# Softmax batches of nine units for twelve, and dot products split every five units, in a graph-attention layer

## Chip, cores and metric

The kernel runs on one core of a Trainium2 chip. The metric is the device time of one execution in microseconds (us). All times below come from the profile of the kernel before, or from its timed runs.

## The reference

A single-head graph-attention layer over 100,000 nodes of width 128 and 50,000 edges sorted by destination, then a residual and a layer norm:

```python
z_node = x @ Wn.T;  z_edge = edge_attr @ We.T
logits = z_node[src] @ a_src + z_node[dst] @ a_dst + z_edge @ a_e
e = leaky_relu(logits, 0.2)
ex = exp(e - segment_max(e, dst)[dst])
alpha = ex / segment_sum(ex, dst)[dst]
h = segment_sum(alpha[:, None] * z_node[src], dst)
out = layernorm(x + h)
```

## The kernel before

Nodes are taken in tiles of 128. Three tiles are a group, and each group has two windows of 128 edges. A unit is two groups: six tiles and four windows. There are 131 units (`NU`); the last has two tiles and two windows. A prologue on all engines finds the windows, computes the edges' part of the score, and checks that the input is regular. After it, each engine runs a loop over steps t, written out when the program is built, and semaphores tie the engines together. What is told here is the loop for regular inputs, the one that runs.

In step t, unit t enters and older units leave:

- POOL gathers the source rows of each window (`gather`, L381): four indirect DMAs for each unit, into a ring of `GR` = 4 units. The gather of unit u waits until TensorE has transposed unit u-4.
- PE (TensorE) transposes the gathered rows of unit t (`pe_src`, L770), projects those of unit t-1 (`pe_project`, L785), and then, if unit t-1 is the last of a sub-batch, runs `pe_b` (L850) for all units of that sub-batch: 8 small matmuls for each unit, which carry each node's dot product to its edges, into `row_bank`. Then it aggregates an old unit (`pe_agg`, L965 and L970). PE's `pe_src` of the next step stands behind all that.
- DVE (VectorE) takes, for k from 0 to 5, the dot product of tile k of unit t (`dve_dot`, L803, in place 4k of 24 places), two comparisons that make `match` (L834, at k of 2 and 4), the layer-norm statistics of the unit aggregated in step t-1 (`dve_stats`, L984), and from k = 2 on the four weighted selection matrices of the unit that PE aggregates in step t+1 (`dve_select`, L953). So the first dot of a step is the step's first instruction on DVE. At the end of a step that ends a sub-batch, `dve_split` (L817, L820, L823, L826) splits the sub-batch's dot products into three bf16 parts. These four operations depend each on the one before.
- ACT (ScalarE) moves results out of PSUM (L777, L793, L977), takes the exponential, and normalises four to six tiles in each step (L1039).

A softmax batch is a run of units whose windows are handled together, one window in each partition row. After its last unit c, DVE runs thirteen parts (`dve_rows`, L862 to L925) in steps c+1, c+2 and c+3, at the places of `ROWS_AT`: the sum of the three bf16 parts out of PSUM (L862), the addition (L875), a mask, leaky ReLU, two scans for the maximum, subtraction, two scans for the sum, and, back in columns, a clamp, a reciprocal (L920) and a product (L925). Between them PE makes three transposes and ACT one exponential. The parts L886 to L912 work on 128 elements in each row whatever the batch holds; L862, L875, L916, L920 and L925 work on as many columns as the batch has windows.

The layer norm's inverse deviation is found once for each block of `RB` = 6 units (`dve_rstd`, L995 to L1022, and `act_root`, L1028 and L1030, between its third and fourth part) in step `AGG` + 2 of the block's last unit, which is step 23, 29, 35 and so on.

Batches and sub-batches come from these lines:

```python
for size in [FIRST] + [B] * 9 + [4, 6]:      # L79
    batches.append(range(at, at + size))
for batch in batches:                        # L86
    for a in range(batch[0], batch[-1] + 1, SUB):
        subs.append(range(a, min(a + SUB, batch[-1] + 1)))
for u in batch:                              # L93
    AGG[u] = max(AGG.get(u - 1, -1) + 1, batch[-1] + 4)
```

With `FIRST` = 13 the first unit is aggregated in step 16, and every later unit u in step u+16; `NORM` follows from `AGG` and the blocks. In the first five steps DVE also multiplies and sums chunks of edge attributes (`dve_edges`, L586 and L591), after that step's split.

Of the kernel before, what the change touches and what calls it, by code (L numbers as in the profile page):

```python
# [21 lines left out]
GR = 4  # L22
RR = 3
MR = 8
B = 12
FIRST = 13
SUB = 6
RB = 6
XR = 29
ZR = 16  # L30
# [11 lines left out]
def gnn_layer(nc, x, src, dst, edge, Wn, We, Wa, out):  # L42
# [33 lines left out]

    batches = []
    at = 0
    for size in [FIRST] + [B] * 9 + [4, 6]:  # L79
        batches.append(range(at, at + size))  # L80
        at += size
    assert at == NU
# [3 lines left out]
# [3 lines that stand above are left out]
    sub_of = {u: s for s, units in enumerate(subs) for u in units}  # L89
# [31 lines left out]
    with ctx:  # L121
        def sb(name, shape, dt=fp32):
            return ctx.enter_context(nc.sbuf_tensor(name, shape, dt))
# [106 lines left out]
        match = sb("match", [P, MR, 2, UW * P], bf16)  # L230
        b_node = sb("b_node", [P, 2, SUB * UT])
        b_left = sb("b_left", [P, SUB * UT])
        b_three = sb("b_three", [P, 2, SUB * UT, 3], bf16)
        b_edge = sb("b_edge", [P, FIRST * UW])
# [1239 lines left out]
```

How the kernel before makes its waits and increments, by code:

```python
        def at_least(eng, sem, value):  # L352
            if value > 0:
                eng.wait_ge(sem, value)
# [4 lines left out]
        def x_here(eng, u):  # L360
            if u == TAIL:
                eng.wait_ge(tail_in, 32)
            else:
                eng.wait_ge(x_in[u % XS], 16 * (u // XS + 1))
# [1 line left out]
        def load_x(sp, u):  # L366
            if u == TAIL:
                sp.wait_ge(tail_zero, 1)
                sp.dma_start(x_tail[:, 0, :], x[u * UT * P:u * UT * P + P, :]).then_inc(tail_in, 16)
                sp.dma_start(x_tail[0:LAST, 1, :], x[N - LAST:N, :]).then_inc(tail_in, 16)
                return
            at_least(sp, x_in[u % XS], 16 * (u // XS))
            if u >= XR:
                sp.wait_ge(stored[(u - XR) % XS], 16 * ((u - XR) // XS + 1))
            sp.dma_start(x_ring[:, u % XR, :, :],
                         x[u * UT * P:(u + 1) * UT * P, :].rearrange("(k p) d -> p k d", p=P)
                         ).then_inc(x_in[u % XS], 16)
# [10 lines left out]
        def load_edge(sp, c):  # L388
            if c >= 2:
                sp.wait_ge(edge_v_used, c - 1)
            sp.dma_start(edge_v_in[:, c % 2, :, :],
                         edge_v[:, c * CH:(c + 1) * CH, :]).then_inc(edge_v_arrived[c % 2], 16)
# [1 line left out]
        def prologue_sync(sp):  # L394
# [9 lines left out]
                sp.dma_start(to[0:E].rearrange("(a b) -> a b", a=16), a.rearrange("(a b) -> a b", a=16)  # L404
                             ).then_inc(pads_out, 16)
            sp.wait_ge(pads_set, 2)
            for to, a in ((dst_pad, far), (src_pad, none), (score_pad, none)):
```

## Time and profile before

| | us |
|---|---|
| median of 3 runs (818.22 to 821.28) | 820.35 |
| the profiled execution's own time | 821.91 |
| its span, first to last instruction | 820.1 |
| busy in the span: DVE, PE, ACT, POOL | 726.4, 691.0, 570.6, 540.7 |
| TensorE's mean granted clock, share of full speed | 0.943 |

Times in rows count from the span's start. An engine's busy time is the time in which at least one of its instructions ran. On DVE one instruction starts before the one ahead of it has ended, so the price of an operation there is the distance from its start to the next start rather than its own duration. A bracket at the end of a timeline row gives the idle time ahead of the instruction and what ended it.

### The profile page before, as it was taken

The numbers are of one execution on the slowest core, as the hardware profiler recorded it, in microseconds if no ns is written. First come the engines' busy times: TensorE is split into PE (matmuls) and PEld (weight loads), VectorE is DVE, ScalarE is ACT, GpSimd is POOL, SyncE is SP. The second block draws the span as 40 slices with busy tenths as digits, with TensorE's granted clock in tenths as the row PEclk, the third lists the DMA queues.
The fourth block names the chain that finished last, engine by engine and source line by source line (L and its number), as shares of the span: only waits on it lengthen the run. The fifth ranks groups of instructions, "written<-read, shape, count | busy, mean of one in ns | idle before, by whom it ended". The sixth has DMA issues, their size and how long they took to land.

```text
span 820.1 us, 18768 instructions
## 1 busy us (share of the span) xinstructions
PE 691.0 (84%) x5460; PEld 601.0 (73%) x5460; DVE 726.4 (89%) x3707; ACT 570.6 (70%) x1480; POOL 540.7 (66%) x557
## 2 busy tenths in 40 slices
PE   6954242699998999999999999999999999988992
PEld 5954242588887888788788888888888888777771
DVE  3768293789999799999999999999999999999895
ACT  2212121346888789789889789789789888887677
POOL 3577757777777777777777777777777777750000
PEclk9998566699999899999999999999999999999997
DMA  8786936833788588788789889799788788762336
GB/s 274 229 251 205 254 81 166 232 110 98 197 241 252 165 241 253 208 239 253 221 227 256 225 228 252 220 233 254 217 238 255 209 244 252 212 174 92 97 116 197
DMA packets 246691, 171.54 MB, mean 209 GB/s; under 512 B 16687, under 2 KB 236204, under 8 KB 246556
## 3 DMA queue, kind: packets, MB, share of 16 engines
q1 hardware_dynamic: 228588, 130.66, 55.4%
q0 software_dynamic: 17424, 35.73, 16.9%
q10 hardware_dynamic: 576, 3.93, 1.3%
q8 instruction: 45, 0.74, 0.4%
q14 instruction: 58, 0.48, 0.2%
HBM read 117.88 MB, written 52.79 MB: 208 GB/s over the span
## 4 chain that ended last, share of the span: by engine, by line
DVE 37%; PE 26%; POOL 15%; issue 9%; ACT 6%; DMA 5%; SPq 1%; ACTq 0%; DVEq 0%; POOLq 0%
POOL src_rows L381 13%; PE y_bank L970 11%; DVE select L953 10%; PE y_bank L965 8%; DVE junk L803 7%; DVE bn L984 7%; DVE match L834 4%; ACT x_ring L1039 3%; PE z_bank L785 3%; PE t_bank L770 2%; PE row_bank L850 2%; DMA x_ring<-dst_pad,start 2%; DMA rel_bc<-rel_rows 1%; SPq L375 1%; DVE x_ring L586 1%
## 5 line engine op out<-in xcount | busy, mean ns | idle before, releaser
L381 POOL DMA_INDIRECT src_rows<-in_x,src_cols x522 | 511.6, 980 | 164.7 <-issue 158.5
L970 PEld LDWEIGHTS y_bank<-zs_ring,select 128*128 128x128 f32 x2086 | 275.9, 193 | 69.9 <-issue 1.8
L1039 ACT ACTIVATE x_ring<-x_ring,shift,rstd 128x128 f32<-128x128 f32 x730 | 315.1, 485 | 0.0
L970 PE MATMUL y_bank<-zs_ring,select 128*128 128x128 f32 x2086 | 276.6, 276 | 0.0
L965 PE MATMUL y_bank<-x_ring,ident 128*128 128x384 f32 x520 | 217.6, 500 | 22.5 <-DVE select L953 22.4
L984 DVE BATCH_NORM_STATS2 bn<-x_ring 128x6 f32<-128x128 f32 x780 | 218.3, 283 | 6.4 <-ACT x_ring L977 6.2
L953 DVE TENSOR_SCALAR select<-node_iota,rel_cols,w_cols 128x256 f32<-128x256 f32 x522 | 216.4, 414 | 1.0 <-PE y_bank L970 0.9
L803 DVE CUSTOM_DVE_ANT_0 junk<-x_ring,v_dst_row 128x128 bf16<-128x128 f32 x780 | 214.3, 279 | 2.9 <-issue 1.4
L977 ACT ACTIVATE x_ring<-y_bank 128x384 f32<-128x384 f32 x260 | 126.2, 485 | 103.5 <-PE y_bank L970 102.8
L785 PE MATMUL z_bank<-wn_v,src_t 128*128 128x129 f32 x1044 | 148.8, 289 | 1.1 <-ACT zs_ring L793 1.1
L777 ACT ACTIVATE src_t<-t_bank 128x512 f32<-128x512 f32 x131 | 77.8, 594 | 87.8 <-PE t_bank L770 87.0
L785 PEld LDWEIGHTS z_bank<-wn_v,src_t 128*128 128x128 f32 x1044 | 137.2, 205 | 1.6 <-issue 1.3
L770 PE MATMUL t_bank<-ident,src_rows 128*128 128x128 f32 x522 | 85.1, 288 | 43.8 <-DMA src_rows<-in_x,src_cols 43.7
L834 DVE TENSOR_SCALAR match<-rel_bc,tile_node 128x512 bf16<-128x512 f16 (+1 forms) x262 | 92.1, 351 | 18.7 <-DMA rel_bc<-rel_rows 18.7
L965 PEld LDWEIGHTS y_bank<-x_ring,ident 128*128 128x128 f32 x520 | 79.2, 193 | 29.3 <-issue 25.5
L770 PEld LDWEIGHTS t_bank<-ident,src_rows 128*128 128x128 f32 x522 | 63.6, 148 | 47.3 <-DMA src_rows<-in_x,src_cols 46.6
L793 ACT ACTIVATE zs_ring<-z_bank 128x258 f32<-128x258 f32 x261 | 87.0, 376 | 10.5 <-PE z_bank L785 9.3
L803 DVE DVE_READ_ACCUMULATOR2_ANT b_node<- 128x1 f32 x782 | 61.3, 78 | 0.1
L850 PE MATMUL row_bank<-b_three,match 128*128 128x3 bf16 x1043 | 30.1, 165 | 24.1 <-DVE b_three L826 24.0
L850 PEld LDWEIGHTS row_bank<-b_three,match 128*128 128x128 bf16 x1043 | 28.7, 97 | 28.0 <-DVE b_three L826 27.8
L510 PEld LDWEIGHTS y_bank<-v_edge,src_t 128*128 128x128 f32 x120 | 27.5, 333 | 0.2 <-ACT src_t L558 0.2
L558 ACT ACTIVATE src_t<-t_bank 128x512 f32<-128x512 f32 (+1 forms) x16 | 9.1, 570 | 24.4 <-PE t_bank L498 24.4
(141 smaller groups left out, 319.7 us busy)
## 6 DMA issues: line engine op xcount, KB each, us to landing
x_ring<-in_x SPq DMA_DIRECT2D x130, 384.0 KB
out<-x_ring SPq DMA_DIRECT2D x130, 384.0 KB, 4.0
rel_bc<-rel_rows SPq DMA_DIRECT2D x130, 128.0 KB
x_ring<-in_edge_attr SPq DMA_DIRECT2D x9, 960.0 KB, 5.0
src_rows<-in_x,src_cols POOLq DMA_INDIRECT x522
x_ring<-in_edge_attr ACTq DMA_DIRECT2D x4, 960.0 KB, 5.9
rows_ring<-window_rows SPq DMA_DIRECT2D x9, 48.4 KB
window_rows<-x_ring SPq DMA_DIRECT2D x2, 195.0 KB, 3.7
```

Source lines behind the costliest of these rows:

```text
L381: pool.indirect_dma_start(out=src_rows[:, u % GR, w, :], out_offset=None, in_=x[:, :], in_offset=bass.IndirectOffsetOnAxis(ap=src_cols[:, ...
L770: last = nc.tensor.transpose(t_bank[u % 2][:, w * P:(w + 1) * P], src_rows[:, u % GR, w, :], ident[:, :])
L785: last = nc.tensor.matmul(z_bank[i][:, j * (D + 1):(j + 1) * (D + 1)], src_t[:, u % 2, w * P:(w + 1) * P], wn_v[:, :], start=True, stop=True)
L793: nc.scalar.activation(zs_ring[:, u % ZR, 2 * i:2 * i + 2, :].rearrange("p w d -> p (w d)"), z_bank[i][:, 0:2 * (D + 1)], ACT.Copy).then_i ...
L803: ins = nc.vector.tensor_tensor_reduce(out=junk[:, k, :], in0=x_tiles(u, k).rearrange("p k d -> p (k d)"), in1=v_dst_row[:, :], scale=1.0, ...
L834: ins = nc.vector.tensor_single_scalar(match[:, u % MR, m, 0:n], rel_bc[:, u % RR, 0:n], tile_node[:, m:m + 1], op=ALU.is_equal)
L953: ins = nc.vector.tensor_scalar(select[:, u % 2, w, :], node_iota[:, 1:2 * P + 1], rel_cols[:, g, j:j + 1], w_cols[:, k % 4, at:at + 1], A ...
L965: nc.tensor.matmul(bank[:, 0:group_tiles(u) * D], ident[:, :], x_tiles(u, GT * i, group_tiles(u)).rearrange("p k d -> p (k d)"), start=Tru ...
L970: last = nc.tensor.matmul(bank[:, m * D:(m + 1) * D], select[:, u % 2, 2 * i + j, (m - j) * P:(m - j + 1) * P], zs_ring[:, u % ZR, 2 * i + ...
L977: nc.scalar.activation(x_tiles(u, GT * i, group_tiles(u)).rearrange("p k d -> p (k d)"), y_bank[n % 3][:, 0:group_tiles(u) * D], ACT.Copy) ...
L984: ins = nc.vector.bn_stats(bn6[:, j % 2, UT * (u - blocks[j][0]) + k, :], x_tiles(u, k).rearrange("p k d -> p (k d)"))
L1039: ins = nc.scalar.activation(tile, tile, ACT.Identity, scale=rstd[:, j % 3, at:at + 1], bias=shift[:, j % 3, at:at + 1])
```

## The change

Batches between the first (13 units) and the last two (4 and 6) have nine units in place of twelve, and there are twelve of them in place of nine. Sub-batches have at most five units in place of six: a batch of nine is split 5 and 4, where one of twelve was split 6 and 6; the first batch 5, 5, 3 in place of 6, 6, 1; the last 5 and 1 in place of 6. All else stays as written.

```diff
-B = 12
+B = 9
 FIRST = 13
-SUB = 6
+SUB = 5
...
-    for size in [FIRST] + [B] * 9 + [4, 6]:
+    for size in [FIRST] + [B] * 12 + [4, 6]:
         batches.append(range(at, at + size))
         at += size
     assert at == NU
```

## Rows read from the trace of the kernel before

**Rows 1.** Windows: busy us of each engine, clock, DMA in a twelve-step stretch

```profile
422.30:483.20 60.90, 57.47 (x483) 49.79 (x483) 59.95 (x329) 52.23 (x139) 46.27 (x49) 1.00 0.84 234
```

**Rows 2.** Waits in that stretch: us in total, times, longest

```profile
POOL src_rows L381 <- issue: 14.9, 49, 0.3
...
PE y_bank L965 <- DVE select L953: 2.0, 4, 1.1
```

**Rows 3.** Timeline of DVE: first dots of steps 67, 71, 73 and 76

```profile
422.16 0.29 DVE L803 CUSTOM_DVE_ANT_0 junk<-x_ring,v_dst_row 128x128 bf16<-128x128 f32 x1
...
439.57 0.28 DVE L803 CUSTOM_DVE_ANT_0 junk<-x_ring,v_dst_row 128x128 bf16<-128x128 f32 x1
...
450.99 0.29 DVE L803 CUSTOM_DVE_ANT_0 junk<-x_ring,v_dst_row 128x128 bf16<-128x128 f32 x1
...
467.76 0.28 DVE L803 CUSTOM_DVE_ANT_0 junk<-x_ring,v_dst_row 128x128 bf16<-128x128 f32 x1
```

**Rows 4.** Groups by line and shape on DVE: busy us, mean ns

```profile
L920 DVE RECIPROCAL inv_cols<-sum_cols 128x48 f32<-128x48 f32 x9 | 3.8, 425 | 0.0
...
L862 DVE TENSOR_REDUCE b_edge<-row_bank 128x48 f32<-128x144 f32 x9 | 2.7, 304 | 0.7 <-PE row_bank L850 0.7
...
L920 DVE RECIPROCAL inv_cols<-sum_cols 128x16 f32<-128x16 f32 x1 | 0.2, 223 | 0.0
...
L862 DVE TENSOR_REDUCE b_edge<-row_bank 128x16 f32<-128x48 f32 x1 | 0.2, 196 | 0.0
```

**Rows 5.** Timeline of DVE: splits of 36 and of 24 tiles

```profile
421.29 0.18 DVE L817 CAST b_three<-b_node 128x36 bf16<-128x36 f32 x1
...
715.29 0.18 DVE L817 CAST b_three<-b_node 128x24 bf16<-128x24 f32 x1
...
716.07 0.29 DVE L803 CUSTOM_DVE_ANT_0 junk<-x_ring,v_dst_row 128x128 bf16<-128x128 f32 x1
```

**Rows 6.** Timeline of DVE: its waits between 178 and 274 us, two left out

```profile
178.34 0.29 DVE L984 BATCH_NORM_STATS2 bn<-x_ring 128x6 f32<-128x128 f32 x1 [0.45 <-ACT x_ring L977]
...
268.34 0.31 DVE L862 TENSOR_REDUCE b_edge<-row_bank 128x48 f32<-128x144 f32 x1 [0.74 <-PE row_bank L850]
...
272.06 0.29 DVE L984 BATCH_NORM_STATS2 bn<-x_ring 128x6 f32<-128x128 f32 x1 [2.21 <-ACT x_ring L977]
...
273.94 0.28 DVE L889 TENSOR_TENSOR zt<-row_bank,rows_ring 48x128 f32<-48x128 f32 x1 [1.58 <-PE row_bank L931]
```

**Rows 7.** Timeline of PE: units 36 and 37 wait for gathers

```profile
258.14 0.66 PE L770 MATMUL t_bank<-ident,src_rows 128*128 128x128 f32 x4 [0.76 <-DMA src_rows<-in_x,src_cols]
...
264.66 0.66 PE L770 MATMUL t_bank<-ident,src_rows 128*128 128x128 f32 x4 [1.90 <-DMA src_rows<-in_x,src_cols]
```

**Rows 8.** Windows of 3 us behind that wait; the third number from the end is the clock

```profile
264.00:267.00 3.00, 2.34 (x17) 2.27 (x18) 3.00 (x19) 1.64 (x4) 2.10 (x3) 0.70 1.05 313
267.00:270.00 3.00, 3.00 (x53) 2.39 (x51) 2.08 (x12) 1.15 (x3) 2.38 (x3) 0.50 0.46 126
270.00:273.00 3.00, 3.00 (x17) 2.56 (x16) 0.29 (x1) 1.25 (x3) 2.39 (x3) 0.66 0.18 53
```

**Rows 9.** Waits over the whole span, and one of them in DVE's timeline

```profile
DVE square L1008 <- ACT root L1030: 7.1, 13, 1.0
...
442.88 0.20 DVE L1008 TENSOR_TENSOR square<-root 128x36 f32<-128x36 f32 x1 [0.47 <-ACT root L1030]
```

**Rows 10.** Timelines of DVE, PE and POOL around the first split

```profile
104.59 0.08 DVE L803 DVE_READ_ACCUMULATOR2_ANT b_node<- 128x1 f32 x1
...
111.03 0.20 DVE L817 CAST b_three<-b_node 128x36 bf16<-128x36 f32 x1
...
112.01 1.44 PE L850 MATMUL row_bank<-b_three,match 128*128 128x3 bf16 x48 [17.12 <-DVE b_three L826]
...
103.06 1.04 POOL L381 DMA_INDIRECT src_rows<-in_x,src_cols  x1 [0.30 <-issue]
...
114.68 1.01 POOL L381 DMA_INDIRECT src_rows<-in_x,src_cols  x1 [5.88 <-PE t_bank L770]
```

## The prediction, made before the changed kernel ran

> **What bounds the kernel now.** I read the page first (busy shares and slices), then windows cut at the softmax batches, the waits inside them, and last the timelines of DVE, PE and POOL.
>
> The window of twelve steps [rows 1] shows DVE busy 59.95 of 60.90 us and PE 57.47. The five such stretches between 361 and 665 us take 60.6 to 61.0. Two engines near full leave open which one leads, and the waits decide it [rows 2]: PE waits for DVE's selection matrices, 2.0 us in that stretch, while no wait of DVE for PE stands there at all. So from about 300 us to the end of the unit loop a DVE operation that is added moves everything behind it.
>
> POOL is the second candidate. It has a gap of 0.3 us ahead of each of 49 gathers and no other wait in the stretch [rows 2], so it issues as fast as it can. Yet PE's last wait for a gathered row is at 264.66 us [rows 7]. After that the gathers arrive in time by a few us.
>
> Ahead of that lies another regime. The first gathers are held up by PE, which waits 17.12 us for the first split [rows 10]. From there POOL issues without a pause, and PE and DVE follow it. The last time DVE waits for PE in this regime is 178.34 us [rows 6]. From there it has no idle worth naming until 268 us, where three waits cost it 0.74 + 2.21 + 1.58 = 4.53 us.
>
> The reader should also see what does not move. Every unit u is aggregated in step u+16 with either batch size, since the first batch keeps its 13 units and `AGG` goes on by one from there. The normalisation follows it. The number of steps, the blocks of six and the four gathers of each unit are the same. The edit only adds work inside the steps, and shifts it.
>
> **Batches.** Price of one batch now: steps 67 to 70 hold neither rows, split nor rstd, and take 439.57 - 422.16 = 17.41 us, 4.35 each [rows 3]. Steps 73 to 75 carry one batch's thirteen parts and take 467.76 - 450.99 = 16.77 [rows 3], so a batch of twelve units costs 16.77 - 13.06 = 3.71 us. With nine units only the column-wise parts shrink. From 48 to 16 columns the reciprocal falls from 425 to 223 ns and the reduction from 304 to 196 [rows 4]: 0.31 us for 32 columns, 0.12 for the 12 that go. A batch of nine costs 3.59. All of these batches run after 178.34 us, where DVE is not idle: 12 x 3.59 - 9 x 3.71 = **+9.7 us**. The bounds are 8.5 (a batch at 3.4, if some of the 3.71 is POOL's interference, which the plain steps have too) and 11.1 (no shrinking at all).
>
> **Splits.** Four dependent operations of 36 tiles take from 421.29 to the next dot at 422.16 [rows 3, 5], 0.87 us; of 24 tiles 716.07 - 715.29 = 0.78 [rows 5]. Thirty tiles lie halfway, 0.825. After 178.34 us the kernel before splits 17 times up to unit 120 (14.8 us), the changed one 11 times 30 tiles and 12 times 24 (18.4 us): **+3.6 us**. At the end the last batch is split twice rather than once, at most one more of 0.78: **+0.75**. PE's small matmuls are as many as before, in shorter bursts.
>
> The sum of added DVE work is 14.0 us. [...]
>
> **What comes back.** First, the 4.53 us of idle at 268 to 274. PE had waited 0.76 and 1.90 us for gathers of units 36 and 37 [rows 7], its clock fell to the lower level [rows 8], and DVE then waited for PE. In the changed kernel DVE has done, between 178 us and step 37, two batches and four splits (10.4 us) where it now has one and three (6.3): it comes 4.1 us later, less what the other refunds take off, so 2 us at least. The gathers are no later, so PE's 2.66 us of waiting shrink to 0.7 or nothing, and without the wait I expect no fall of the clock. Bounds 0 and 4.5, taken **-4.0**, nearer to full because the lateness covers most of the wait.
>
> Second, DVE waits for ACT's root 13 times, 7.1 us in all [rows 9]; nine of these, about 0.5 each, lie between 190 and 690 us, each in the rstd step that comes after a run of plain steps in which PE and ACT fall behind DVE. Such runs get shorter with a split every four or five steps, and in every second batch the rstd step falls on the middle step of the rows (batch ends 21, 39, 57 against rstd steps 23, 41, 59), which puts DVE work between the two halves. Bounds 0 and 4.4, taken **-3.0**, nearer to full because both reasons work on most of them.
>
> Third, the start. The first split moves from the end of step 5 to the end of step 4, ahead of the last edge chunk. Today the split starts at 111.03, PE's burst at 112.01, and POOL's blocked gather at 114.68 [rows 10]. In the changed kernel the split can start when step 4's dots end, 104.7; PE's burst, 8 of 48 matmuls shorter, at 105.7, and POOL goes on at about 108.1. But POOL is then stopped one unit earlier: unit 10, today at 103.06, waits until 108.1, and its four gathers take 5 to 6 us, so unit 11 starts at 113.1 to 114.1 in place of 114.68. Behind the split stand the edge chunk and the edge scores, 0.9 us later; POOL asks for these only after unit 11, which covers it. Bounds 0 and -1.5, taken **-1.0**. The split of step 17 falls into DVE's idle time ahead of 178 us and costs nothing; without that cover it would cost 0.8.
>
> The added transposes (three for each of three batches), exponentials and row loads go to PE, ACT and SP. PE has 3.4 us free in twelve steps [rows 1], some 0.4 of which these take for each batch; SP's loads come a batch ahead. I cost them at nothing; without that cover it would be some 1 us.
>
> **Sum.** 9.7 + 3.6 + 0.75 - 4.0 - 3.0 - 1.0 = +6.0 us. On the profiled execution's own 821.91 that is 827.9. This execution lies 1.56 above the median of the runs, so on the median the forecast is 820.35 + 6.0 = **826.4 us**, with its own range from 822 (low batch price, all refunds) to 830.5.
>
> **The rivals.**
> (A) The forecast, chance 0.60.
> (B) Nothing comes back but the start: gathers are late again at some other place and the root waits stay. For it: POOL's pace, 60.9 us for 48 gathers [rows 1, 2], is hardly faster than DVE's. Against: DVE comes later, POOL doesn't. 820.35 + 14.0 - 1.0 = 833.4. Chance 0.14.
> (C) Faster: the gathers set the pace all along and DVE's added work hides behind them. Then only the start (-1.0) and the regained idle (-4.5) count: 814.9. For it: POOL is never blocked [rows 2]. Against: no wait of PE for a gather after 264.66. It decides if PE still waits for gathers after 300 us in the changed kernel. Chance 0.07.
> (D) The clock. Where rows and rstd meet in one step, PE waits for DVE longer than in any step of the stretch now, and a wait of 1.90 us was followed by three windows at 0.70, 0.50 and 0.66 [rows 7, 8]: 3 x (0.30 + 0.50 + 0.34) = 3.4 us of PE's work lost. Six batches meet so. PE has slack for part of it; if half of each loss reaches DVE, 6 x 1.7 = 10.2 us more, 836.6. It decides if PE's work behind such a wait lasts longer than DVE's next two steps. Chance 0.08. The Trainium skill (TensorE: Matmul & The Clock Gate, the section on oscillation) warns of waits that recur each round for this reason; the trace before shows one such fall between 160 us and the tail, the one of [rows 8].
> (E) No change: the added work disappears in idle time that I did not see, and the time stays near 820.4. Against: DVE's idle time is 0.95 us in 60.9 [rows 1]. Chance 0.11.
>
> **Range and chances.** About 0.5%, 4.1 us, is what a measurement of this kernel tells from no change. The forecast lies 2 us above that bound and its refunds are uncertain by 3: of its 0.60 I count 0.38 as slower, 0.21 as no change, 0.01 as faster. With B and D slower, C faster, E the same: slower 0.60, same 0.32, faster 0.08. The range from 819.5 to 834 leaves out C and most of D, and takes in B and E.
>
> **What would show it.** Right: DVE's twelve batches of 36 windows at about 3.6 us and splits at 0.8; DVE's busy time up by some 13 to 14 us; no waits of DVE between 260 and 280 us; steps averaging 5.16 us against 60.9 / 12 = 5.07; fewer root waits; POOL's stop at unit 10, with unit 11 about 1 us earlier. Wrong: waits of PE for gathers after 300 us (C or B), a clock under 1.00 between 300 and 700 us (D), or DVE's busy time up but the span not (E). The step I trust least is the refund at 268 to 274.

## The result, and the profile after

The changed kernel takes 824.53 us (median of 16 runs, 820.13 to 827.86), the kernel before 820.07 (16 runs, 815.90 to 821.72). The ratio is 1.0061, 95% interval 1.0046 to 1.0076: 5.0 us slower, 3.8 to 6.2 (the medians alone are 4.5 apart). It is slower, as the likeliest case of the forecast had it (826.4, own range 822 to 830.5); the interval reaches just below the 0.5% that the forecast took as its bound. One run of all those below, 832.43 us with splits of 5 and 7, counts as slow and stands in no comparison.

The profiled execution is the slowest of the 16, with 827.86 us and a span of 826.1. The first lines of its page and the shares of the chain that ended last:

```profile
span 826.1 us, 18874 instructions
...
PE 696.2 (84%) x5469; PEld 606.0 (73%) x5469; DVE 738.2 (89%) x3773; ACT 572.1 (69%) x1483; POOL 541.8 (66%) x557
...
DVE 45%; PE 23%; POOL 9%; issue 8%; DMA 7%; ACT 5%; SPq 1%; ACTq 0%; DVEq 0%; POOLq 0%
```

DVE's busy time is 11.8 us longer than before (726.4). Next the loop in one window, from DVE's first dot of step 40 to that of step 130, first in the kernel before and then in the changed one. The columns are those of [rows 1]: the stretch, its length, busy us of PE, PEld, DVE, ACT and POOL, clock, DMA share and GB/s.

```profile
285.14:741.94 456.80, 430.74 (x3603) 372.69 (x3604) 449.61 (x2465) 391.74 (x1027) 340.35 (x351) 1.00 0.83 231
```

```profile
280.51:748.80 468.29, 438.67 (x3633) 379.32 (x3631) 460.88 (x2525) 394.89 (x1035) 345.10 (x355) 0.99 0.81 226
```

The reader is to see three things. The changed kernel reaches step 40 4.6 us earlier. It then needs 11.5 us more for ninety steps, 5.20 a step in place of 5.08. Of these 11.5, DVE is busy 11.3: its idle time, 7.4 us in place of 7.2, takes nothing off. And the clock, 1.00 before, is 0.99. DVE's busy time over the whole span, 11.8 us up, is less than the 13 to 14 that the forecast named as a sign.

DVE's groups that answer to [rows 4], its timeline around a split of 30 tiles ([rows 5]), and its wait for the root ([rows 9]) in the changed kernel:

```profile
L920 DVE RECIPROCAL inv_cols<-sum_cols 128x36 f32<-128x36 f32 x12 | 4.2, 349 | 0.0
L862 DVE TENSOR_REDUCE b_edge<-row_bank 128x36 f32<-128x108 f32 x12 | 3.1, 262 | 0.0
```

```profile
353.92 0.18 DVE L817 CAST b_three<-b_node 128x30 bf16<-128x30 f32 x1
354.71 0.32 DVE L803 CUSTOM_DVE_ANT_0 junk<-x_ring,v_dst_row 128x128 bf16<-128x128 f32 x1
```

```profile
DVE square L1008 <- ACT root L1030: 4.8, 7, 1.2
```

A batch lost 0.12 us by its shorter columns, a split of 30 tiles takes 0.79 us, and seven root waits are left of thirteen. Between 260 and 280 us DVE has no wait at all ([rows 6] had three).

The start, answering to [rows 10]:

```profile
106.23 0.20 DVE L817 CAST b_three<-b_node 128x30 bf16<-128x30 f32 x1
```

```profile
107.19 1.23 PE L850 MATMUL row_bank<-b_three,match 128*128 128x3 bf16 x40 [15.94 <-DVE b_three L826]
```

```profile
103.33 0.94 POOL L381 DMA_INDIRECT src_rows<-in_x,src_cols  x1 [0.30 <-issue]
109.64 0.94 POOL L381 DMA_INDIRECT src_rows<-in_x,src_cols  x1 [5.36 <-PE t_bank L770]
...
114.64 0.94 POOL L381 DMA_INDIRECT src_rows<-in_x,src_cols  x1 [0.30 <-PE t_bank L770]
...
120.13 0.94 POOL L759 DMA_INDIRECT x_ring<-score_pad,start  x1 [0.59 <-DMA score_pad<-score_rest]
```

POOL is now stopped at unit 10 (the second row is its first gather), and unit 11 starts at 114.64 (the third row), although this execution came to step 4 1.5 us later than that of before. The last line is a wait that the kernel before doesn't have: POOL asks for the edge scores and they aren't there yet.

One more thing is new, in PE's timeline:

```profile
354.87 1.16 PE L850 MATMUL row_bank<-b_three,match 128*128 128x3 bf16 x40 [1.83 <-DVE b_three L826]
355.88 0.89 PE L965 MATMUL y_bank<-x_ring,ident 128*128 128x384 f32 x2
356.61 1.36 PE L970 MATMUL y_bank<-zs_ring,select 128*128 128x128 f32 x8
357.77 1.49 PE L965 MATMUL y_bank<-x_ring,ident 128*128 128x384 f32 x2
359.05 1.81 PE L970 MATMUL y_bank<-zs_ring,select 128*128 128x128 f32 x8
...
362.67 1.05 PE L970 MATMUL y_bank<-zs_ring,select 128*128 128x128 f32 x8
```

and in windows of 3 us over the same place (the third number from the end is the clock):

```profile
353.00:356.00 3.00, 1.17 (x42) 1.14 (x42) 2.90 (x18) 1.90 (x6) 2.09 (x4) 1.00 0.62 180
356.00:359.00 3.00, 3.00 (x13) 2.18 (x13) 3.00 (x16) 0.99 (x3) 2.39 (x3) 0.70 0.76 228
359.00:362.00 3.00, 3.00 (x21) 2.95 (x20) 2.60 (x16) 1.37 (x4) 2.32 (x3) 0.73 0.82 217
362.00:365.00 3.00, 3.00 (x22) 2.47 (x21) 2.81 (x16) 3.00 (x9) 2.15 (x3) 1.00 0.74 213
```

PE waits 1.83 us for a split, is busy 1.17 us of 3, and then groups of eight matmuls that take 1.05 us at a clock of 1.00 (2.4 GHz) take 1.36 and 1.81: the engine runs part of these windows at its lower level, 1.2 GHz. In step 53, which this is, the split ends a step that also holds the root chain: DVE's operations for the inverse deviation, ahead of ACT's root and behind it. That happens every 18 steps (35, 53, 71, 89, 107). The waits of PE for a split in such steps between 300 and 700 us are 1.83 us all four times, in other steps 0.31 to 0.42. Behind three of the four (steps 53, 71 and 107) the clock falls, to 0.64 to 0.67 over a window of 4 us. In the kernel before, PE's longest wait for a split in that stretch is 0.5 us, and no window of 4 us has a clock under 0.99.

### The profile page after: what moved, and what is told of

It is laid out like the page before. It is cut to its first block, busy times and chain, and to the rows that moved or that the text cites. A ratio compares the mean times of both kernels' runs of the same rounds, so it can differ in the third digit from the quotient of the medians.

```text
span 826.1 us, 18874 instructions
## 1 busy us (share of the span) xinstructions
PE 696.2 (84%) x5469; PEld 606.0 (73%) x5469; DVE 738.2 (89%) x3773; ACT 572.1 (69%) x1483; POOL 541.8 (66%) x557
## 4 chain that ended last, share of the span: by engine, by line
DVE 45%; PE 23%; POOL 9%; issue 8%; DMA 7%; ACT 5%; SPq 1%; ACTq 0%; DVEq 0%; POOLq 0%
DVE select L953 12%; PE y_bank L970 10%; DVE junk L803 9%; DVE bn L984 8%; PE y_bank L965 7%; POOL src_rows L381 7%; DVE match L834 5%; ACT x_ring L1039 3%; PE z_bank L785 2%; PE t_bank L770 2%; DMA x_ring<-dst_pad,start 2%; PE row_bank L850 2%; DMA src_rows<-in_x,src_cols 2%; DMA rel_bc<-rel_rows 1%; SPq L375 1%
## 5 line engine op out<-in xcount | busy, mean ns | idle before, releaser
L953 DVE TENSOR_SCALAR select<-node_iota,rel_cols,w_cols 128x256 f32<-128x256 f32 x522 | 216.2, 414 | 0.9 <-PE y_bank L970 0.8
L977 ACT ACTIVATE x_ring<-y_bank 128x384 f32<-128x384 f32 x260 | 126.2, 485 | 102.1 <-PE y_bank L970 101.0
```

Source lines behind the costliest of these rows:

```text
L953: ins = nc.vector.tensor_scalar(select[:, u % 2, w, :], node_iota[:, 1:2 * P + 1], rel_cols[:, g, j:j + 1], w_cols[:, k % 4, at:at + 1], A ...
L977: nc.scalar.activation(x_tiles(u, GT * i, group_tiles(u)).rearrange("p k d -> p (k d)"), y_bank[n % 3][:, 0:group_tiles(u) * D], ACT.Copy) ...
```

## The experiments

All kernels start from the kernel before. Where the splits are changed, the loop that makes `subs` takes the sizes from a list for each batch; the lines shown here are shortened. In those kernels a line number is three higher than in the kernel before (L953 is L956). Ratios are to the kernel before, run beside them.

**1. The first split alone.**

```
sizes = [5, 5, 3] if k == 0 else [6, 6] ...      # was 6, 6, 1
```

> The kernel before, with only the first batch's dot products split 5, 5, 3 in place of 6, 6, 1. My theory: POOL is stopped at unit 10 rather than unit 11, and unit 11's gather starts some 1.4 us sooner after the start of step 4 (114.68 - 102.80 = 11.9 us before, 114.64 - 104.32 = 10.3 us in the changed kernel). All that follows the gathers up to 264 us comes 1.0 to 1.4 us earlier: time -1.0 to -1.4 us. Rival: the stall at units 36 and 37 is set by the memory traffic and not by when POOL issues; then unit 37's transposes begin where they do now and the time does not change.

Measured: 818.62 us, 0.9986 (0.9971 to 1.0001). The interval reaches from 2.4 us faster to no change: at most a small gain. POOL stops at unit 10 and waits 1.58 us for the edge scores. Unit 11's gather starts 10.3 us after the start of step 4 in place of 11.9, as the theory had it. But the lead does not last: unit 37's transposes begin at 264.5 us in place of 264.66, which is what the rival said.

**2 and 3. Ballast.** Every second dot product is done a second time in six steps, with a result that nothing uses: 18 operations, 3.7 us of DVE work, once ahead of the idle time at 268 us and once deep in the loop.

```
if 28 <= t <= 33 and k % 2 == 0:      # ballast_late: 88 <= t <= 93
    tensor_tensor_reduce(out=junk_2[:, k, :], x_tiles(t, k), v_dst_row, ..., accum_out=spare[:, k:k+1])
```

> The kernel before, with every second dot product of steps 28 to 33 done twice (into tiles that nobody reads): 18 more DVE operations of 0.205 us each, 3.7 us of work, ahead of the idle time at 268 to 274 us. My theory, that this idle time pays for DVE work done before it: DVE's three waits there fall from 4.53 us to under 1, no clock fall at 265, and the time changes by 0 to +1 us. Rival one, that all DVE work added after 178 us is paid in full: +3.7 us. Rival two, that the gathers set the pace all along: 0, and PE goes on waiting 2.7 us for units 36 and 37.

> The same 18 operations in steps 88 to 93, sixty steps later and at the same places in the cycle of twelve steps. My theory, DVE sets the pace there: +3.0 to +3.7 us (less at most the root wait of 0.5 us in step 95). Rival one (paid in full wherever it stands): +3.7 us as in the early place. Rival two (gathers set the pace): 0, with PE waiting for gathers somewhere after 300 us in the kernel before, which its trace does not show.

Measured: early 820.51, 1.0009 (0.9994 to 1.0024); late 821.99, 1.0035 (1.0015 to 1.0055), 2.9 us. Late work is paid; early work costs 0.7 us (none to 2.0). By the means of their runs, made beside each other, it is 2.0 us cheaper than late work (0.5 to 3.5). The early trace has no wait of DVE between 260 and 280 us and no fall at 265, but one at 241 us, behind a wait of PE of 1.16 us. One thing went against the forecast: ballast_late runs the same instructions as the kernel before up to step 88, and its trace has no wait of DVE between 260 and 280 us. The idle time of [rows 6] isn't in every execution. And PE waits there for gathers at 442 and 448 us (0.71 and 1.24 us), ahead of the ballast, which the trace of the kernel before doesn't show.

**4. The change with the old first split** (everything else as changed).

```
sizes = [6, 6, 1] if k == 0 else [5, 4] ...      # the change has 5, 5, 3
```

> The changed kernel with the first batch split 6, 6, 1 as before; the other splits 5 and 4. My theory: the start's gain is lost, unit 11's gather starts 11.9 us after the start of step 4 and the time is 1.0 to 1.4 us above that of the changed kernel, +5.5 to +6 us on the kernel before. It has one split fewer of DVE's work at the end of step 17, which is hidden. Rival: the start's shift is lost in the wait for the first aggregation and the time is that of the changed kernel, +4.5 us.

Measured: 825.95, 1.008 (1.0054 to 1.0106), from 821.59 to 828.42. The interval overlaps that of the changed kernel. The profiled execution is the fastest one of six. Between 300 and 700 us it has the same four waits for splits at the end of steps with the root chain, of 1.72 to 1.84 us, and the clock falls behind none of them.

**5. The change with four units ahead of five** (4, 5 in each batch of nine; the same number of splits of the same sizes, but none ends in a step with the root chain).

```
sizes = [5, 5, 3] if k == 0 else [4, 5] if n == 9 else ...      # the change has 5, 4
```

> The changed kernel with each batch of nine split 4 and 5 in place of 5 and 4, so that no split ends a step that also holds the root chain (steps 35, 53, 71, 89, 107 in the changed kernel). The work is the same to within 0.1 us. My theory, formed from the traces so far: the span from step 40 to step 130 was 468.3 us in the changed kernel's profile with three falls of TensorE's clock (at 357, 449 and 637 us, each behind such a step), and 463.0 in the same loop when no clock fell; PE's wait of 1.8 us ahead of the burst behind such a step is the cause. Then this kernel shows no fall between 300 and 700 us, takes 463 us from step 40 to 130, and its time is 2 to 3 us below that of the changed kernel, 821.5 to 822.5. Rival: the falls come of themselves and have no link with these steps; then its time is that of the changed kernel, 824.5.

Measured: 821.56, 1.0033 (1.0017 to 1.0049): about half of the change's loss, as the theory had it. Steps 40 to 130 take 462.3 us in place of 468.3. The falls behind splits are gone. Against the theory the clock still falls twice (from 291 and 383 us), in steps where rows and rstd meet, behind waits of PE of 1.76 and 1.70 us; DVE waits for neither.

**6. The smaller batches alone** (batches of nine, still split every six).

```
B = 9;  [FIRST] + [B] * 12 + [4, 6];  sizes 6, 6, 1 / 6, 3
```

> Batches of nine with sub-batches of at most six, as in the kernel before: 6 and 3 in each batch, 6, 6, 1 in the first, 6 in the last; 29 splits in place of 30. Theory: DVE's added work is that of the change less 0.7 us at the end, no split ends a step with a root chain, so there is no clock fall in the loop; the start is that of the kernel before. Time +2 to +3.5 us on the kernel before, that is 1 to 2 below the changed kernel. Rival one, that the sub-batches of five are what costs: no change against the kernel before. Rival two, that batches cost their full 8.5 us and nothing comes back: +8 to +12 us.

Measured: 823.35, 1.0046 (1.0027 to 1.0064), 3.8 us, at the upper end of what the theory had. No clock falls in its loop. The batches carry most of the loss.

**7. More splits alone** (batches of twelve, split 4, 4, 4).

```
sizes = [6, 6, 1] if k == 0 else [4, 4, 4] if n == 12 else [n]
```

> Batches of twelve as before, each split 4, 4, 4 in place of 6, 6; first and last batch as before. Nine more splits: 27 x 0.78 - 18 x 0.87 = 5.4 us more work for DVE, no more batches. Theory: DVE sets the pace, 5.4 us less the root waits (nine of 0.5, most go) and a part of the idle time at 268 to 274: +1 to +3 us. Rival, paid in full: +5.4 us. Rival, splits are hidden behind PE or the gathers: 0.

Measured: 819.67, 0.9993 (0.9978 to 1.0007). Nine more splits cost nothing (1.8 us less to 0.6 more), where the theory had +1 to +3. The rival named this time, but its reason doesn't hold: DVE isn't hidden behind another engine, it is busy 452.0 of 456.7 us from step 40 to step 130. From step 40 to step 130 DVE's seven root waits, 3.3 us in the kernel before, are all gone, and the selection matrices are shorter. Their group in that stretch, before and then with splits of four:

```profile
L953 DVE TENSOR_SCALAR select<-node_iota,rel_cols,w_cols 128x256 f32<-128x256 f32 x361 | 150.5, 417 | 0.0
```

```profile
L956 DVE TENSOR_SCALAR select<-node_iota,rel_cols,w_cols 128x256 f32<-128x256 f32 x361 | 148.1, 410 | 0.0
```

**8. Larger batches** (thirteen, split 7, 6; the end 8, 6; first batch 5, 5, 3).

```
SUB = 7;  [FIRST] + [13] * 8 + [8, 6];  sizes 7, 6 / 4, 4 / 6
```

> The other direction: batches of thirteen, eight of them between the first and two last ones of 8 and 6, split 7 and 6 (4 and 4, and 6, at the end); the first batch split 5, 5, 3. One batch fewer than the kernel before (11 in place of 12) and 21 splits in place of 23. Theory: DVE has 3.5 + 1.5 = 5 us less to do; the gathers can give at most about that, since their own pace, never held up after 115 us, ends some 5 us ahead of DVE's in the kernel before. Time -2 to -4.5 us, with waits of PE for gathered rows appearing after 300 us. Rival, that DVE's work is paid one for one: -5 us and no such waits. Rival, gathers set the pace already: 0.

Measured: 815.94, 0.9953 (0.9934 to 0.9972). One batch and two splits fewer (and the first split moved) make it faster by 3.9 us, as the theory had it. PE waits for gathers again, up to 406 us:

```profile
345.05 0.66 PE L773 MATMUL t_bank<-ident,src_rows 128*128 128x128 f32 x4 [0.19 <-DMA src_rows<-in_x,src_cols]
...
399.41 0.66 PE L773 MATMUL t_bank<-ident,src_rows 128*128 128x128 f32 x4 [0.58 <-DMA src_rows<-in_x,src_cols]
...
405.90 0.66 PE L773 MATMUL t_bank<-ident,src_rows 128*128 128x128 f32 x4 [1.86 <-DMA src_rows<-in_x,src_cols]
```

So the gathers are only a few us behind DVE, as the forecast said. The changed kernel is slower, and waits for none after 300 us. The clock falls twice in this loop, behind waits for the splits of steps 71 and 77 (1.81 and 0.94 us).

**9 and 10. The place of the split by itself.** Batches of twelve as before, two splits each as before, but 5, 7 (the first split always ends in a step with the root chain) against 7, 5 (none does).

```
sizes = [6, 6, 1] if k == 0 else [5, 7] if n == 12 else [n]      # splits_75: [7, 5]
```

> The kernel before, batches of twelve, each split 5 and 7 in place of 6 and 6: as many splits and batches, the same work, but the first split of each batch now ends steps 29, 41, 53 and so on to 113, all of which hold a root chain. Theory: behind most of these eight steps PE waits some 1.8 us for the split, TensorE's clock falls for some of them (three of five in the changed kernel's profile), and each fall costs DVE about 1.2 us: time +2 to +6 us on the kernel before, with falls of the clock between 290 and 690 us. Rival: the place of a split does not matter, 0.

> The same the other way round, 7 and 5: the first split ends steps 19, 31, 43 and so on, none of which holds a root chain. Theory: 0, within 1 us of the kernel before, no fall of the clock between 300 and 700 us. Rival (uneven sub-batches cost by themselves): as splits 5 and 7.

Measured: 5, 7 took 823.40, 1.0034 (1.0011 to 1.0056); 7, 5 took 819.88, 1.0004 (0.9985 to 1.0023). The intervals overlap, but the two ran beside each other, and their means are 3.4 us apart (1.3 to 5.5). The granted clock that is kept for every run says the same: averaged over the span and the runs it is 0.943 with 5, 7, and 0.952 with 7, 5 and in the kernel before. The traces tell the two apart plainly. PE's first waits for splits after 400 us with 5, 7, and then with 7, 5:

```profile
419.12 1.16 PE L853 MATMUL row_bank<-b_three,match 128*128 128x3 bf16 x40 [1.82 <-DVE b_three L829]
452.26 1.56 PE L853 MATMUL row_bank<-b_three,match 128*128 128x3 bf16 x56 [0.46 <-DVE b_three L829]
480.12 1.20 PE L853 MATMUL row_bank<-b_three,match 128*128 128x3 bf16 x40 [1.83 <-DVE b_three L829]
```

```profile
424.83 1.56 PE L853 MATMUL row_bank<-b_three,match 128*128 128x3 bf16 x56 [0.48 <-DVE b_three L829]
449.25 1.16 PE L853 MATMUL row_bank<-b_three,match 128*128 128x3 bf16 x40 [0.35 <-DVE b_three L829]
485.81 1.56 PE L853 MATMUL row_bank<-b_three,match 128*128 128x3 bf16 x56 [0.47 <-DVE b_three L829]
```

The windows behind the wait at 480.12:

```profile
480.00:483.00 3.00, 2.88 (x44) 2.28 (x45) 3.00 (x19) 0.15 (x1) 2.39 (x3) 0.57 1.08 294
483.00:486.00 3.00, 3.00 (x12) 2.39 (x11) 2.46 (x16) 1.25 (x3) 2.32 (x3) 0.50 0.66 144
486.00:489.00 3.00, 3.00 (x22) 2.87 (x21) 1.88 (x10) 1.51 (x4) 2.16 (x3) 0.79 0.76 210
```

and DVE's two longest waits in them:

```profile
485.08 0.29 DVE L987 BATCH_NORM_STATS2 bn<-x_ring 128x6 f32<-128x128 f32 x1 [0.54 <-ACT x_ring L980]
...
487.56 0.41 DVE L956 TENSOR_SCALAR select<-node_iota,rel_cols,w_cols 128x256 f32<-128x256 f32 x1 [1.12 <-PE y_bank L973]
```

DVE is busy 2.46 and 1.88 us of 3 here: the lower clock reaches the engine that sets the pace. All seven coinciding splits from 290 to 700 us wait 1.70 to 1.83 us; four of them are followed by a fall. With 7, 5 no wait for a split is longer than 0.48 us in that stretch, and no window of 4 us from 300 to 700 us has a clock under 0.99.

**11. Larger batches with the splits kept clear of the root chain** (the batch of eight in the middle).

```
[FIRST] + [13] * 4 + [8] + [13] * 4 + [6];  sizes 5, 5, 3 / 7, 6 / 4, 4 / 6
```

> Batches of thirteen with the one of eight in the middle: 13 first, then 13, 13, 13, 13, 8, 13, 13, 13, 13, 6, split 7 and 6, so that no split ends a step with a root chain (in the kernel of thirteens those of steps 71 and 77 did, with clock falls at 445 and 476 us). Theory: 1 to 2 us below the kernel of thirteens, about 814.5, no clock fall between 300 and 700 us, and PE waits more for gathers. Rival: the gathers already set the pace of the kernel of thirteens, then the same time, about 816.

Measured: 812.92, 0.9913 (0.9890 to 0.9936), faster than both kernels. Its page:

```profile
span 811.2 us, 18738 instructions
...
PE 689.5 (85%) x5457; PEld 601.8 (74%) x5457; DVE 720.3 (89%) x3689; ACT 570.7 (70%) x1479; POOL 534.6 (66%) x557
```

DVE's busy time is 6.1 us under that of before. Two parts of the theory failed. The clock falls once between 300 and 700 us, at 657 us, behind a wait of PE of 1.64 us in a step where rows and rstd meet. And PE waits less for gathers, not more: after 273.6 us (2.70 us) for none.

**The stages beside each other.** Us between DVE's first dots of these steps, one profiled execution of each kernel:

| kernel | 4 to 20 | 20 to 40 | 40 to 130 | 130 to end |
|---|---|---|---|---|
| before | 74.8 | 107.5 | 456.8 | 78.2 |
| first_split | 74.9 | 104.7 | 457.1 | 76.5 |
| ballast_early | 76.4 | 106.9 | 456.3 | 76.6 |
| ballast_late | 75.9 | 103.1 | 461.3 | 76.6 |
| splits_444 | 77.5 | 102.9 | 456.7 | 78.2 |
| splits_75 | 74.1 | 106.1 | 458.4 | 78.2 |
| splits_57 | 77.3 | 104.3 | 465.0 | 76.5 |
| changed kernel | 72.6 | 103.6 | 468.3 | 77.3 |
| after_first6 | 75.3 | 102.0 | 463.0 | 77.3 |
| after_45 | 72.1 | 104.7 | 462.3 | 77.3 |
| batches_only | 74.6 | 104.1 | 463.7 | 78.1 |
| b13 | 73.2 | 101.6 | 461.2 | 76.4 |
| b13_mid8 | 73.7 | 102.1 | 456.4 | 76.3 |

## Why the prediction was right, step by step

**What bounds the kernel: right.** DVE's work in the loop is paid (ballast_late, 2.9 us for 3.7) and ahead of 268 us hardly (ballast_early). In the loop this holds narrowly: the profiles of first_split and ballast_late, with batches of twelve, have late waits of PE for gathers of 0.5 to 1.2 us. Rival C fell with this: after 300 us the changed kernel has no wait of PE for a gather. E fell too, since DVE's added work in the loop didn't disappear: 11.3 us of DVE there and 11.5 us of time. And B fell, since the root waits did come back. One reading was loose: of the waits that the forecast calls DVE's for PE, those at 178.34 and 272.06 us ended with ACT, which moves PE's results ([rows 6]).

**Batches: right, a little too dear.** From the timelines, as the sum of each operation's start to the next start, a batch of 36 windows costs 3.36 us (3.30 to 3.45) and one of 48 costs 3.53, so 12 x 3.36 - 9 x 3.53 = +8.5 against the forecast +9.7. That is the forecast's lower bound (its own 3.4 us a batch would have given 8.8). The difference between two steps that the forecast took (3.71) held some 0.2 of other things. Batches_only shows that this is where the loss is.

**Splits: the price right, a refund missing.** 0.79 and 0.78 against 0.825 and 0.78. Splits_444 shows that nine more of them are repaid in full, and not by the root waits alone. There, seven root waits of 3.3 us go, and the 361 selection matrices get 2.4 us shorter. In after_45 the selection matrices of steps 40 to 130 take 148.3 us in place of 150.1 (360 of each) and the match matrices 62.3 in place of 63.1, 2.6 us together. The forecast had no such term. The traces show part of the reason. A selection matrix takes 0.39 us, but more at one place beside a gather, as here in the kernel before:

```profile
437.87 0.94 POOL L381 DMA_INDIRECT src_rows<-in_x,src_cols  x1 [0.30 <-issue]
...
438.32 0.61 DVE L953 TENSOR_SCALAR select<-node_iota,rel_cols,w_cols 128x256 f32<-128x256 f32 x1
```

Of the 360 in steps 40 to 130, 56 take 0.49 to 0.61 us in the kernel before (the others 0.41 at most), 39 are as slow in splits_444 and 40 in after_45. All 42 that start 0.42 to 0.60 us behind the start of one of POOL's gathers are among the 56, and of the other 318 only 14. So how many are slow depends on how DVE's steps lie against the gathers; no run tried it.

**Root waits: right.** From 190 to 690 us nine waits of 4.4 us became two of 1.3: 3.1 against 3.0.

**The refund at 268 to 274: right for the execution that was read, too large for the median.** From step 20 to step 40 the changed kernel's profile is 3.9 us shorter than that of before. But the six kernels with batches of twelve and no ballast there average 104.8, the four with nine 103.6: 1.2 us. DVE's idle time in these steps says the same, 4.1 us on average against 2.9. In full the stall of [rows 6] stood in one profile of six. Two more, first_split and splits_75, have PE's wait for unit 37 (1.79 and 2.40 us) but no fall behind it, and DVE waits 1.5 and 1.6 us in place of 4.5; the other three have neither. So some 3 of the 4.5 us came with the fall. This was the step that the forecast trusted least, and it is the one that failed: a term of 4.0 that is about 1.

**The start: the shift right, its cover wrong, its worth open.** Unit 11's gather starts 10.3 us after step 4 in all five profiles with the first split at five, and 11.9 to 12.0 in the eight others. That the late edge scores would be covered is refuted: POOL waits 0.59 us for them in the changed kernel and 1.58 in first_split. What is left of the gain the runs don't settle. From step 4 to step 20 the five take 72.1 to 74.9 us and the eight 74.1 to 77.5, 2.4 less on average. But with batches of twelve first_split's 179.6 us up to step 40 lie within the 179.1 to 182.3 of five executions with the old first split. The times show less: 0.9986 with an interval that reaches 1.0001, and overlapping intervals for the changed kernel and after_first6.

**The clock: rival D's mechanism, at another place.** The forecast gave D the steps where rows and rstd meet. In the changed kernel no fall between 300 and 700 us stands behind these; in after_45 two do, and cost DVE no wait, and in b13_mid8 one does. What does cost is a split at the end of a step with the root chain. DVE has more to do ahead of the split there, PE runs out of work and waits 1.83 us, and its clock falls. Splits_57 against splits_75 shows this with the splits' place alone, and after_45 against the change with the same work. What one fall costs can be read against after_first6, whose instructions from step 20 on are those of the change and whose loop has no fall. In the changed kernel the three steps behind each of the three falls are longer by 1.4, 0.8 and 1.1 us, 3.2 of the 5.3 by which the two profiles differ from step 40 to step 130. The other 2.1 stand in steps behind no fall, so not all of the difference is the clock's. The medians put the changed kernel some 2.3 us above after_45 (1.0061 - 1.0033 of 820). Equal waits are followed by a fall in some executions and not in others (none of four in after_first6). That the falls make the runs spread from 820 to 828 us isn't shown: in the 16 runs the mean granted clock and the time don't go together (the slowest has 0.950, the fastest 0.953), and the kernel before, whose profile has none behind splits, spreads by 6 us too.

**The sum.** Without falls behind splits after_45 is 2.7 us slower than before. In the stages of the table that is 463.0 - 457.1 = +5.9 in the loop (means of the three kernels with nine units and no falls behind splits, and of the five with twelve that have neither ballast in the loop nor coinciding splits) and some -3.5 ahead of step 40 (177.3, the mean of all four kernels with nine units, against 180.7, the mean of the five with twelve and the old first split, ballast_early left out). The change of place adds 2.3. That the forecast's 6.0 lies near the measured 5.0 is in part luck: the refund at 268 was too large by 3 and the clock was left out by 2, against batches 1 too dear and 2.6 us that selection and match matrices gave back unforeseen. These four would make 7.5 of the 6.0; the 2.5 us left over may stand ahead of step 40, in the table's first column, where executions of almost the same code differ by 3 us.

**Open.** Why PE's wait ahead of 268 and the falls behind equal waits stand in some executions only. Where all of b13_mid8's 7.1 us comes from: its loop is as long as that of before, and its profile gains ahead of step 40 and at the end, where executions of one kernel differ by some us.

## What to carry to other kernels

Work that an engine pays once for each batch wants larger batches when that engine sets the pace (of 9, 12 and 13 units the largest was fastest here). Pieces that only move a hand-over can cost less than their duration, since other waits shrink with them. Two periodic pieces of the pacing engine want steps of their own: where they meet, the next engine waits, and here its clock fell. A stall read from one profile is a property of that execution until a second one shows it, and a sum that comes out near the measured time isn't yet a right sum.

## What the runs showed of the hardware

- Equal waits of PE didn't have equal consequences. Of four waits of 1.83 us between 300 and 700 us in the changed kernel three were followed by a fall of the granted clock to 0.64 to 0.67 over 4 us, and one (at 542.54) was not; in splits_57 four of seven; in after_first6 none of four. A wait of 2.40 us (splits_75, at 265.1) was followed by none, one of 0.94 (b13, at 475.0) by one.
- A selection matrix on DVE took 0.39 us, but 0.49 to 0.61 us in all 42 cases of 360 in which it started 0.42 to 0.60 us behind the start of one of POOL's gathers (kernel before, steps 40 to 130). With the same operations in another order the 360 took 148.3 us (after_45) or 150.1 (the changed kernel).
- The stall of 4.5 us at 268 us was there in one execution and absent in another that had run the same instructions up to that point.
